# Gated down weights through a diagonal on TensorE, and the last sequence of a two-layer network finished by 128-token tiles

**Trace summary.** How to read it: one execution, slowest core, us unless ns; L and a number is a source line. 1 busy time by engine, 2 the same in 40 slices (tenths; PEclk the granted TensorE clock), 3 DMA queues, 4 the chain that set the end, 5 groups by cost and what they waited for, 6 DMA issues and landing times. The chain is left out here.

```text
span 216.8 us, 2918 instructions; the slowest of 8 cores (214.0 to 216.8 us)
## 1 busy us (share of the span) xinstructions
PE 166.7 (77%) x838; PEld 110.8 (51%) x838; DVE 179.5 (83%) x375; ACT 137.0 (63%) x376; POOL 53.0 (24%) x74
## 2 busy tenths in 40 slices
PE   2679868688675478978866989999788998774665
PEld 1333512222244435746644767897665896542464
DVE  2279959989999999999999896869996788999930
ACT  2444942194156518977789898989999777524221
POOL 4303019200030896091312211132111011080000
PEclk9999876976999889999999999999999999999957
DMA  4699000000000000000000000000000000000101
GB/s 88 141 224 282 17 0 0 0 5 0 0 0 0 3 0 0 0 5 0 3 0 0 0 0 3 2 2 0 3 0 0 0 3 2 2 0 0 51 0 48
DMA packets 6978, 4.78 MB, mean 22 GB/s; under 512 B 1201, under 2 KB 6321, under 8 KB 6962
## 3 DMA queue, kind: packets, MB, share of 16 engines
q1 hardware_dynamic: 6962, 4.59, 8.5%
HBM read 4.06 MB, written 0.52 MB: 21 GB/s over the span
## 5 line engine op out<-in xcount | busy, mean ns | idle before, releaser
L1311 PE MATMUL ps<-wguT,hqcol 128*128 128x352 f32 x64 | 21.3, 468 | 2.6 <-ACT hqcol L786 2.4
L1672 DVE SCALAR_TENSOR_TENSOR hid<-hidcol,hid 128x704 f32<-128x704 f32 (+2 forms) x20 | 18.6, 929 | 0.6 <-ACT hidcol L799 0.4
L1827 DVE TENSOR_TENSOR_SCAN state<-beta,outer 128x512 f32<-128x512 f32 x16 | 18.4, 1200 | 0.0
L1337 PE MATMUL ps<-wdT_gated,hidcol 128*128 128x128 f32 (+1 forms) x96 | 14.3, 310 | 4.1 <-ACT hidcol L808 4.1
L1337 PEld LDWEIGHTS ps<-wdT_gated,hidcol 128*128 128x128 f32 (+1 forms) x96 | 13.7, 224 | 5.2 <-issue 5.0
L1311 PEld LDWEIGHTS ps<-wguT,hqcol 128*128 128x128 f32 x64 | 11.3, 190 | 8.3 <-issue 3.8
L420 POOL TENSOR_TENSOR rstd_of_f<-squares_f,minus_half 128x2 f32<-128x2 f32 x8 | 6.0, 747 | 35.6 <-ACT hq L648 35.6
L1213 PE MATMUL ps<-hcol,wv_rep 128*128 128x512 f32 x16 | 10.7, 820 | 1.9 <-DVE outer L1822 1.9
L1205 PE MATMUL ps<-rope,wqk 128*64 128x512 f32 x32 | 10.2, 768 | 0.9 <-DVE rope L1809 0.9
L793 ACT ACTIVATE th<-ps 128x352 f32<-128x352 f32 x16 | 7.2, 465 | 5.4 <-PE ps L1311 3.2
L1320 PE MATMUL ps<-const,hid 128*128 128x128 f32 (+1 forms) x48 | 7.4, 295 | 4.1 <-DVE hid L1673 4.1
(11 more groups left out here) (250 smaller groups left out, 497.2 us busy)
## 6 DMA issues: line engine op xcount, KB each, us to landing
out<-xb SPq DMA_DIRECT2D x4, 128.0 KB, 1.9
state<-in_wmod SPq DMA_DIRECT2D x1, 384.0 KB, 7.9
xa<-in_x SPq DMA_DIRECT2D x2, 128.0 KB, 2.2
outer<-in_wqk SPq DMA_DIRECT2D x1, 256.0 KB, 4.5
ex<-in_w_gate_up SPq DMA_DIRECT2D x2, 128.0 KB, 3.1
xa<-in_x SPq DMA_DIRECT2D x1, 256.0 KB, 6.8
state<-in_wmod SPq DMA_DIRECT2D x1, 256.0 KB, 5.6
hid<-in_w_gate_up SPq DMA_DIRECT2D x2, 128.0 KB, 4.6
```

The source lines that it names most:

```text
L1311: t_.matmul(bank(f"f{l}_{'gu'[g]}{t}", u)[:, 0:I_FF], hqcol[l][:, toks(u)][:, t * P:(t + 1) * P], wguT[:, l, g, :], start=True, stop=True) ...
L1337: last = t_.matmul(half(f"f{l}_x", u)[:, t * P:(t + 1) * P], hidcol[l][0:rn, u % SEQ, c, t * P:(t + 1) * P], wdT_gated[0:rn, u, c, :], sta ...
L1672: return v.scalar_tensor_tensor(dst, mag, low, dst, ALU.max, (ALU.add, ALU.subtract)[part])
L1827: return v.tensor_tensor_scan(state[:, m, c, :], beta[:, m, :], src, 0.0, ALU.mult, ALU.add)
```

**Timings so far.**

- time, median of 3: 219.24 us (217.61 to 219.3)
- the profiled execution: 218.62 us, span 216.8 us on its slowest core (the eight: 214.0 to 216.8 us)
- VectorE (DVE) busy: 179.5 us, 83%
- TensorE (PE) busy: 166.7 us, 77%
- ScalarE (ACT) busy: 137.0 us, 63%
- GpSimd (POOL) busy: 53.0 us, 24%

**Task.**

```python
mod = (_silu(c) @ wmod).reshape(B, 6, 1, -1)
sa, ca, ga, sb, cb, gb = (mod[:, k] for k in range(6))
ga = (2 * (ga >= 0) - 1) * maximum(abs(ga), 0.25)      # gb likewise
x = x + ga * attn(layernorm(x) * (1 + ca) + sa)
x = x + gb * ffn(layernorm(x) * (1 + cb) + sb)
...
def fp4_quant_dequant(x):                               # blocks of 16 along the last dim
    scale = maximum(max(abs(xb)) / 6, 1e-12)
    return GRID[searchsorted(MID, abs(xb / scale))] * sign(xb) * scale
def ffn(x, w_gate, w_up, w_down):                       # 128 -> 352 -> 128
    h = silu(fp4_linear(x, w_gate)) * fp4_linear(x, w_up)
    return fp4_linear(h, w_down)
```

**Change tried.**

1. The last sequence (`LAST`) of layer 1's feed-forward goes by tiles of 128 tokens from its scaling to its store: seven VectorE steps on 704 elements become fourteen on 352, and turning, copying, the down product, the copy out and the store come once per tile.
2. GpSimd no longer multiplies wide tiles. ScalarE puts the gates of the four sequences on diagonals (`gate_diag`), one matmul of 512 columns per chunk of the hidden dimension turns the down weights and gates them, and ScalarE copies the result out. The mixed weights go to ScalarE, the gates to VectorE, and the halved values become a half identity.
3. The lists of all engines and the table of PSUM banks are laid out anew, with the same steps otherwise.

```diff
-            def gate_down_weights(l, u):          # GpSimd; gates(), mixed_weights(), halve_values() leave it too
-                g.tensor_tensor(wdT_gated[:, u, :, :], wdT[:, l, :, :], gate_rows[:, u, :].unsqueeze(1).to_broadcast([P, 3, H]), ALU.mult)
...
+            def gates_on_diagonal(l):             # ScalarE
+                for u in range(NB):
+                    ins = s.activation(gate_diag[:, u, :], ident, ACT.Copy, scale=mod_cols[:, l, GB, u:u + 1])
+            def gated_down_out(l, c):
+                act.wait_ge(s_wT, 5 * l + c + 3)
+                if l == 1:
+                    act.wait_ge(s_down[0], NB)
+                s.activation(wdT_gated[0:rn, :, c, :], bank(f"w_d{c}", l)[0:rn, :].rearrange("p (b h) -> p b h", b=NB), ACT.Copy)
+            def mixed_weights(k):
+                s.activation(w_mixed[:, k, 0, :], w_mixed[:, k, 1, :], ACT.Copy, scale=vec[:, 6 + mk:7 + mk])
+                s.activation(w_mixed[:, k, 1, :], w_mixed[:, k, 1, :], ACT.Copy, scale=omix[:, mk:mk + 1])
+            def halve_identity():
+                s.activation(half_ident[:, :], ident, ACT.Copy, scale=0.5)
+            def last_magnitude(t):
+                s.activation(last_mag(t), hid[1][:, UT + t, :], ACT.Abs, scale=MAGIC)
+            def last_copy(t):
+                s.activation(cols[:, 0:2, :], src[:, 0:2, :], ACT.Copy)
+                s.activation(cols[0:rn, 2, :], src[0:rn, 2, :], ACT.Copy)
+            def last_rows(t):
+                s.activation(rows_of_seq(xb, LAST)[:, t, :], half("last_x", t)[:, 0:P], ACT.Copy)
...
-            def repeat_gates(l):                  # TensorE
+            def turn_and_gate_down(l, c):
+                t_.matmul(bank(f"w_d{c}", l)[0:rn, :], wraw_d[l][:, r0:r0 + rn], gate_diag.rearrange("p b j -> p (b j)"), start=True, stop=True)
+            def last_turn(t):
+                for c, (r0, rn) in enumerate(KC):
+                    last = t_.transpose(bank("last_h", t)[0:rn, c * P:(c + 1) * P], hid[1][:, UT + t, r0:r0 + rn], ident)
+            def last_residual(t):
+                t_.matmul(half("last_x", t)[:, 0:P], ident, rows_of_seq(xb, LAST)[:, t, :], start=True, stop=False)
+            def last_down(t):
+                for c, (r0, rn) in enumerate(KC):
+                    last = t_.matmul(half("last_x", t)[:, 0:P], hidcol[1][0:rn, 1, c, t * P:(t + 1) * P], wdT_gated[0:rn, LAST, c, :],
+                                     start=False, stop=(c == 2))
...
+            def gates():                          # VectorE: six steps of 4 to 16 elements
...
+            def last_scale(t, part):
+                w = hid[1][:, UT + t, :].rearrange("p (b e) -> p b e", e=BLK)
+                scale_blocks(part, w, w, blk[1], HBLK + t * (HBLK // UT), HBLK // UT, SCALE_MIN)
+            def last_round(t, part):
+                round_blocks(part, w, m3, blk[1], HBLK + t * (HBLK // UT), HBLK // UT)
...
             b3(1, 3, 1)                           # the end of VectorE's list
             b4q(1, 2, 0)
             b4q(1, 2, 1)
-            b4(1, 3, 0)
-            b4(1, 3, 1)
-            b4(1, 3, 2)
-            b4(1, 3, 3)
+            last_scale(0, 0)
             b4q(1, 2, 2)
-            b4q(1, 3, 0)
-            b4q(1, 3, 1)
-            b4q(1, 3, 2)
+            last_scale(0, 1)
+            last_scale(0, 2)
+            last_scale(1, 0)
+            last_scale(0, 3)
+            last_scale(1, 1)
+            last_scale(1, 2)
+            last_scale(1, 3)
+            last_round(0, 0)
+            last_round(0, 1)
+            last_round(1, 0)
+            last_round(0, 2)
+            last_round(1, 1)
+            last_round(1, 2)
...
             b5(1, 2)                              # the end of TensorE's list
-            b5(1, 3)
+            b6x(1, 2)
             b5d(1, 2)
-            b5d(1, 3)
+            last_residual(0)
+            last_turn(0)
+            pe.wait_ge(s_x4, 3)
+            last_turn(1)
+            last_down(0)
+            last_residual(1)
+            last_down(1)
```

More of the change, by code:

```diff
@@ L82 @@
 POOL_SETUP = 7
+LAST = NB - 1
 ABOVE_LOW, RANGE, TWO_DEN = range(3)
@@ L382, in _ @@
                 sp.dma_start(dst, a[src]).then_inc(s_late, 16)
-            for u in range(NB):
+            for u in range(LAST):
                 sp.wait_ge(s_x4, u + 1)
                 sp.dma_start(out_v[u, :, :, :], rows_of_seq(xb, u)).then_inc(s_out, 16)
-            sp.wait_ge(s_out, 16 * NB)
+            for t in range(UT):
+                sp.wait_ge(s_x4, LAST + t + 1)
+                sp.dma_start(out_v[LAST, :, t, :], rows_of_seq(xb, LAST)[:, t, :]).then_inc(s_out, 16)
+            sp.wait_ge(s_out, 16 * (LAST + UT))
         @block.gpsimd
@@ L475, in biases @@
                 g.tensor_scalar(omix[:, :], vec[:, 6:11], -1.0, 1.0, ALU.mult, ALU.add).then_inc(s_prep, 1)
[L478 to L494, removed]
-            def gate_down_weights(l, u):
[L498 to L510, removed]
             power_a0(0)
             power_a0(1)
+            mix_difference()
+            biases()
             power_a0(2)
-            biases()
-            gates()
             power_z0(0)
@@ L630, in weights_out @@
             def weights_out(l, part):
[L631 to L641, removed]
+                act.wait_ge(s_wT, 5 * l + part + 1)
+                s.activation(wguT[:, l, part, :], bank(("w_g", "w_u")[part], l)[:, 0:I_FF], ACT.Copy).then_inc(s_wcp, 1)
+            def gates_on_diagonal(l):
+                act.wait_ge(s_ident, 16)
+                act.wait_ge(s_gates, 4)
+                if l == 1:
+                    act.wait_ge(s_wT, 5)
+                for u in range(NB):
+                    ins = s.activation(gate_diag[:, u, :], ident, ACT.Copy, scale=mod_cols[:, l, GB, u:u + 1])
+                ins.then_inc(s_diag, 1)
+            def gated_down_out(l, c):
+                act.wait_ge(s_wT, 5 * l + c + 3)
+                if l == 1:
+                    act.wait_ge(s_down[0], NB)
+                rn = KC[c][1]
+                s.activation(wdT_gated[0:rn, :, c, :], bank(f"w_d{c}", l)[0:rn, :].rearrange("p (b h) -> p b h", b=NB), ACT.Copy).then_inc(s_wcp, 1)
+            def mixed_weights(k):
+                act.wait_ge(s_late, 16 * 6)
+                act.wait_ge(s_prep, 2)
+                mk = k if k < 3 else 4
+                s.activation(w_mixed[:, k, 0, :], w_mixed[:, k, 1, :], ACT.Copy, scale=vec[:, 6 + mk:7 + mk]).then_inc(s_mixed, 1)
+                act.wait_ge(s_mixed, 2 * k + 1)
+                s.activation(w_mixed[:, k, 1, :], w_mixed[:, k, 1, :], ACT.Copy, scale=omix[:, mk:mk + 1]).then_inc(s_mixed, 1)
+            def halve_identity():
+                act.wait_ge(s_ident, 16)
+                s.activation(half_ident[:, :], ident, ACT.Copy, scale=0.5).then_inc(s_half, 1)
             def spread_squares(ln, u, rows, spare):
@@ L808, in b5 @@
                 s.activation(hidcol[l][0:rn, u % SEQ, 2, :], half(f"f{l}_hc", u)[0:rn, :], ACT.Copy).then_inc(s_hqc[l], 1)
[L811 to L815, removed]
+            def last_magnitude(t):
+                act.wait_ge(s_hn[1], LAST + t + 1)
+                before(act, s_down[1], LAST, 1, SEQ)
+                s.activation(last_mag(t), hid[1][:, UT + t, :], ACT.Abs, scale=MAGIC).then_inc(s_hmag[1], 1)
+            def last_copy(t):
+                act.wait_ge(s_hqT[1], LAST + t + 1)
+                before(act, s_down[1], LAST, 1, SEQ)
+                cols = hidcol[1][:, 1, :, t * P:(t + 1) * P]
+                src = bank("last_h", t)[:, 0:3 * P].rearrange("p (c t) -> p c t", c=3)
+                s.activation(cols[:, 0:2, :], src[:, 0:2, :], ACT.Copy)
+                rn = KC[2][1]
+                s.activation(cols[0:rn, 2, :], src[0:rn, 2, :], ACT.Copy).then_inc(s_hqc[1], 1)
+            def last_rows(t):
+                act.wait_ge(s_down[1], LAST + t + 1)
+                s.activation(rows_of_seq(xb, LAST)[:, t, :], half("last_x", t)[:, 0:P], ACT.Copy).then_inc(s_x4, 1)
             def b6c(l, u):
@@ L924, in _ @@
             condition()
+            first_modulation()
             copy_angles()
+            a1(0, 0)
+            a1(0, 1)
             repeat_for_half_heads(0)
             repeat_for_half_heads(1)
-            first_modulation()
-            a1(0, 0)
-            a1(0, 1)
             query_key_by_angle()
-            a1b(0)
             weight_magnitudes(0, 0)
             a2(0, 0)
+            a1b(0)
             a3(0, 0)
+            modulations(0)
+            a2(0, 1)
+            a1(1, 0)
             a3(0, 1)
-            a3m(0)
-            a1(1, 0)
+            modulations(1)
+            decay()
+            center_output()
             a1(1, 1)
-            modulations(0)
-            modulations(1)
-            a2(0, 1)
             a2(1, 0)
             a5s(0)
+            weights_out(0, 0)
+            a3m(0)
             a2(1, 1)
+            gates_on_diagonal(0)
+            mixed_weights(0)
             a3(1, 0)
             a3(1, 1)
```

(293 more changed lines are left out.)

304 lines of the change are left out of this document (132 added, 172 removed), and 11 rows, old and new, of the table BANK.

**Forecast.** Near its end the kernel was taken as bound by VectorE, then a serial tail. Terms 3.4 + 2.3 + 1 - 1 - 0.7 = 5.0 us gave 214.0 us, between 210.5 and 217.5 us.

**Outcome.** Run time went down by 3.6%.

The changed kernel takes 211.07 us (median of 4; 209.97 to 211.59) where the kernel before takes 219.27 us (median of 4; 217.61 to 219.33). The ratio is 0.9639, with a 95% interval of 0.9587 to 0.9691: 8.2 us less. The profiled execution took 210.81 us, its slowest core 208.8 us; its eight cores lie between 206.8 and 208.8 us.

A forecast was written before the change was run, and what follows sets the result against it.

The forecast's parts named there:

- the tiled tail: After VectorE's last step: transposes, half-width copy, three products, 128-column copy and half-size store take 5.2 us, not 9.1; gain 3.4 us.
- the split steps: Last sequence on VectorE: fourteen steps in place of seven cost some 0.5 us of fixed time.
- 24 products in 5.07 us: Old tail's down products on TensorE, whose rate the prediction used to price the tiled tail's three products.
- three products: Down products after VectorE's last step in the tiled tail, priced at about 0.65 us.
- VectorE beside GpSimd: While GpSimd gates the down weights, VectorE's 704-wide pair loses 1.5 us and 256-wide pair 0.8; about 2.3 us comes off.
- Layer 0's gating: VectorE's speed beside GpSimd at layer 0's gating: perhaps 1 us gained.
- the gates on VectorE: Early in the kernel, the gates moved to VectorE cost it 1 us.
- more work on ScalarE and TensorE: In the middle, at 18.53 and 17.89 of 20 us, scaled weights and 512-column products are charged 0.7 us.
- The strongest way to a slower end: Middle takes all 5 us of moved work, new order adds 5 us of waits: 224 us; slower by over 1% given 0.07.

**Why the prediction was right in direction and too small.**

The main cause of the 8.2 us is the end of the kernel, in two parts of about the same size. The tail, what follows VectorE's last step, went from 9.0 to 4.6 us (median of the cores): by the runs below, about 1.7 us of that is the shorter work of the tiles and 2.7 us TensorE's clock, which no longer is at half rate there. A stage of VectorE shortly before, from the last gating of layer 1's channel mix to the last product of its hidden rows, in which GpSimd had gated the down weights, went from 22.0 to 17.9 us: 2.8 us of that is VectorE's steps without GpSimd beside them, 1.3 us fewer waits in the new lists. The prediction named the tail and GpSimd, but neither the clock nor a gain by the lists, and forecast 214.0 us; the measured 211.07 us lies within its range of 210.5 to 217.5 us.

- **The tail: right place, mis-sized term, and some luck.** The prediction priced the tiled tail at 5.2 us and its gain, less the split steps, at 3.4 us. The tail was 4.6 us and the gain 4.1 us (4.4 us less 0.3 us for the split). The step that failed was to take the rate of the old tail's rows, 24 products in 5.07 us, as TensorE's own. That tail ran at a granted clock of 0.50 to 0.56. With GpSimd's wide products narrowed to one column and the old tail kept, the same 24 products took 4.88 us on a core at the low clock and 2.84 us on one at the full clock, and the whole old tail 9.0 and 6.3 us. So at the full clock the tiles shorten it by 1.7 us, from 6.3 to 4.6 us, and the other 2.7 us are the clock.

  A second misreading worked the other way: the prediction allowed 0.65 us for three products, but a tile's three products stand as six rows of the trace, and those of the first tile also follow VectorE's last step; they took 0.85 and 0.88 us. That the errors partly cancel, and 5.2 us came near 4.6 us, is luck.

  On the slowest cores TensorE had been busy 0.87 of the 3.7 us ahead of the old tail, and its clock fell; ahead of the new one it was busy 2.13 of 3.3 us, and its clock held at 1.00. With the tiles alone, in the old lists, the kernel took 215.85 us, and the tail was 4.6 us on the cores with the full clock and 6.0 us on those where the clock was still low as the tail began.

  By the Trainium skill, "TensorE: Matmul & The Clock Gate", What's actually happening, the clock gate has two states, 1.2 and 2.4 GHz, and its ratio was measured at these two only. The trace agrees: in the profiled executions the granted clock is 0.50 or 1.00 at every moment, and a stretch at 0.56 or 0.89 holds a change between them.

- **VectorE beside GpSimd: right, and a little larger.** The prediction gave 2.3 us at the end of layer 1, from two pairs of steps; it passed over the step between them, which took 1.10 us in place of 0.42 us. With GpSimd's wide products narrowed and the tiles in, in the old lists, the stage fell from 22.0 to 19.2 us on every core, 2.8 us, all of it in VectorE's busy time (20.1 to 17.3 us for the same 39 steps). Putting four such GpSimd products back into the changed kernel, into a tile that nobody reads, cost 3.3 us, of which 2.2 us stand in four lengthened steps of VectorE. The Trainium skill says, in "SBUF — State Buffer", Who interferes with whom, that a VectorE instruction with two SBUF inputs contends with a GpSimd instruction that reads SBUF, and one with at most one SBUF input outside the two-port modes does not. The trace agrees where it could tell: beside GpSimd the two-input step of 128x256 took 1.17 us in place of 0.42, and the product with one input in PSUM kept its 0.51 us. Two steps of 128x128 with a single tile input slowed as well, from 0.60 to 1.78 us for the pair; whether they ran in a two-port mode no row shows.

- **What the prediction left out: the two parts meet in TensorE's clock.** With the four GpSimd products put back, TensorE was busy 1.18 of 3 us beside the slowed VectorE, its clock fell at 184 to 186 us on seven of eight cores, and the work behind ran slower, for 2.5 us on one core on top of the 2.2 us; without them, in the changed kernel's profile, the clock fell there on no core. A slowed VectorE is not the only way to such a fall: with GpSimd narrowed alone the clock fell at 184 to 185 us on four cores, and their tail then ran at the full level. That kernel took 213.38 us (interval 212.4 to 216.5 us), where the lengthened steps alone would give 216.2 us. So the gains don't add: the tail lost 3.7 us with the tiles alone, 1.9 us with the quiet GpSimd alone and 4.4 us with both; in whole times it is 3.3, 5.7 and 6.5 us, each known to about 2 us.

- **Layer 0's gating and the moved work: nearly even.** The prediction expected 1 us back from layer 0's gating, and charged 1 us for the gates on VectorE and 0.7 us for more work on ScalarE and TensorE. Up to the first running maximum of layer 1, VectorE is busy 95.8 us before and after, and 95.3 us in the old lists with GpSimd narrowed: by this busy time the first two terms are about 0.5 us each, and cancel as forecast. Elapsed times can't show it, since that stage differs by 1 us between executions of the same steps. From there to VectorE's last step of the channel mix the medians are 66.9 us before, 67.2 us after and 66.7 us in the old lists with both parts: the middle is 0.3 us dearer than before, and 0.5 us dearer than in those old lists. The strongest way to a slower end, 5 us of waits in the middle, did not come, with ScalarE at 18.90 of 20 us there.

- **The new lists.** The kernel before with both main parts of the change and its old lists took 212.63 us, 1.6 us more than the changed kernel, with 207.3 against 207.7 us on the median core. So most of the gain needs no new lists. The new ones shorten the stage in which GpSimd had gated from 19.2 to 17.9 us on every core, as VectorE waits 0.6 us in it and not 1.9 us, and give 0.5 us back in the middle. The rest of the 1.6 us is in what befell the slowest core of each, 210.9 and 208.8 us in the profiled executions. In the old lists it reached layer 1's scan at 110.9 us and had a tail of 5.9 us at the low clock; in the new lists it reached the scan at 109.8 us, its tail was 4.6 us, and one fall of the clock, at 118 to 122 us, made its middle 1.3 us longer than on the other cores. What narrows that spread was not tried.

**What to carry to other kernels.**

Before a tail is priced by its rows, read the granted clock of that stretch: a TensorE that starves ahead of the end may run the end at half rate, and a change that keeps its clock up can be worth more than the work it removes (here 2.7 against 1.7 us). A step of GpSimd that reads wide tiles beside a saturated VectorE costs VectorE time even when GpSimd is 24% busy, and can cost as much again behind it (2.2 us beside it and 2.5 us behind it on one core). And split the last unit of a pipeline, where nothing is left to overlap with it: the split cost 0.3 us here, and the tail with the full clock went from 6.3 to 4.6 us.

**What was not expected of the hardware.**

The same program on eight cores, on data of the same shape, spread over 210.3 to 218.2 us in 7 executions of the kernel before, and over 205.7 to 209.8 us in 4 of the changed kernel. Part of it is where TensorE's clock happened to fall. In the run with GpSimd narrowed, four cores met the low clock before VectorE's last step and had a tail of 6.3 us; the other four met it in the tail, with 7.8 to 9.0 us, and the eight ended within 1.8 us of each other.

GpSimd loses to VectorE too. In the kernel before, a mixed-weight product of 128x128, which took 0.62 us just before, stood for 5.14 us while VectorE ran four 128x1024 products of two SBUF tiles in 4.62 us, at about the 1.2 us each that such a step takes elsewhere in that list:

```profile
72.47 0.62 POOL L458 TENSOR_SCALAR w_mixed<-w_mixed,vec 128x128 f32<-128x128 f32 x1
...
73.88 5.14 POOL L458 TENSOR_SCALAR w_mixed<-w_mixed,vec 128x128 f32<-128x128 f32 x1
73.92 4.62 DVE L1857 TENSOR_TENSOR state<-state,qshare 128x1024 f32<-128x1024 f32 x4
```

In the run with GpSimd narrowed the same product, of one column only, still took 4.83 us there, beside the same 4.62 us of VectorE, and 0.28 us elsewhere. So a long GpSimd row is not by itself a sign of time that VectorE lost: here the durations of VectorE's own steps tell which of the two waited.
